# Three waits on the previous group's chain in GpSimd's gather queue of a two-layer graph network

## Chip, cores and metric

One Trainium2 chip, one core. The time is that of the device, in microseconds (us), of one execution of the whole kernel; three executions before the change are given.

## What is computed

6250 nodes with 128 features, 200,000 edges sorted by their target `dst`. Two layers, each added to its input:

```python
edge_index = jnp.stack([src, dst])
h = jnp.maximum(_layernorm(x, axis=-1), 0.0)
x = x + _L0_gnn_ref(h, edge_index, W, att_src, att_dst, bias)
h = jnp.maximum(_layernorm(x, axis=-1), 0.0)
x = x + _L1_gnn_ref(h, edge_index, edge_attr_128, We, be, W1, b1, W2, b2)

def _L0_gnn_ref(...):                       # graph attention, 4 heads of 32
    xp = (x @ W).reshape(n, H, F)
    e = leaky_relu(a_s[src] + a_d[dst], 0.2)
    m = segment_max(e, dst, num_segments=n)
    e = exp(e - m[dst])
    alpha = e / segment_sum(e, dst, n)[dst]
    out = segment_sum(alpha[:, :, None] * xp[src], dst, n)
    return relu(out.reshape(n, H * F) + bias)

def _L1_gnn_ref(...):
    edge_agg = segment_sum(edge_attr @ We + be, dst, num_segments=num_nodes)
    x_comb = concatenate([x, edge_agg], axis=-1)
    neigh = segment_sum(x_comb[src], dst, num_segments=num_nodes)
    return relu((x_comb + neigh) @ W1 + b1) @ W2 + b2
```

## The kernel before

**Three stretches.** Up to about 93 us the kernel normalises x, projects it, and writes a table `table0` of 144 floats a node to memory. From there to about 2100 us it goes once over the edges in 87 groups (NG) of 2304: 128 partitions x J = 18 slots. The last stretch, to the end, multiplies a stored adjacency matrix with the projected nodes (`item2`, L1234) for the second layer.

**One group.** GpSimd issues 18 indirect DMAs (L796), one for each slot j, each of which gathers 128 rows of `table0` by the edge's source into V[b], one of two buffers in `big` (b is the group's parity). When all 18 have landed (semaphore `gat{b}`), VectorE copies the logits out (L1624), and with that a chain begins that goes to and fro between the engines:

- a running maximum over the sorted edges (L1629), carried across partitions through two transposes (L1124, L1128), a scan (L1637) and a small matmul (L1130) whose end is semaphore `cback_b`;
- VectorE finishes the maxima and splits them into three bf16 parts (L1650 to L1499); 18 matmuls with the one-hot selection matrix, the peak matmuls (L1147), bring the peak of each node together: semaphore `mg_b`;
- VectorE merges them with the peaks of before, computes the shift and splits it (L1675 to L1703); 18 matmuls look the shift up for each edge, the look-up matmuls (L1163): semaphore `look`;
- VectorE and ScalarE form the weights, VectorE multiplies V by them in three thirds (L1728), and TensorE adds up V in three thirds of 12 matmuls each (L1180): semaphore `vm_b`, three a group.

Between these stand other pieces of work, in an order written out by hand on each engine: TensorE's sums over the edge attributes (L1119: 6 and then 30 matmuls), the adjacency matrix of the group (matmuls L1109 and L1111, their evacuation by ScalarE, one-hot marks by VectorE in helper line L1463), and the finish of the group before.

**The queues.** GpSimd's queue holds for each group: a wait for the indices `idx{b}`, then the 18 gathers, with a wait for `vm_b` ahead of j = 0, 6 and 12. That one frees the buffer, which the group two before has filled. SyncE's queue issues, in order, in each group: the store of the sums (L509), of the peaks (L496), the next index load (L448), the next peaks, logits and ranks (L486, L487, L491), the next attributes of 1152 KB (L453, behind the attribute sums), the load of the sums (L502), of x (L505), the stores of the residual (L515) and of the projection (L520), and the adjacency store of 1568 KB for the group before (L526).

All DMAs share the core's 16 engines; gathers come from the software queue, all others from the hardware queue.

A second path for node ranges that the windows of a group don't cover (`extra_item` and what follows it) is not run with these inputs.

Of the kernel before, what the change touches and what calls it, by code (L numbers as in the profile page):

```python
# [51 lines left out]
ROW = 144  # L52
# [29 lines left out]
def gnn_kernel(nc, x, src, dst, attr, W, att_src, att_dst, bias0, We, be, W1, b1, W2, b2, out):  # L82
    ctx = ExitStack()
    with ctx:
        def sb(name, shape, dt=FP32):
            return ctx.enter_context(nc.sbuf_tensor(name, shape, dt))

        def sem(name):
            return ctx.enter_context(nc.semaphore(name))

        def dram(name, shape, dt=FP32):
            return nc.dram_tensor(name, shape, dt, kind="Internal").ap()


        table0 = dram("table0", [N, ROW])
# [101 lines left out]
        idx = [sb(f"idx{b}", [128, J], INT32) for b in range(2)]  # L197
# [102 lines left out]
        def s(name):  # L300
            if name not in S:
                S[name] = sem(name)
            return S[name]
# [390 lines left out]
        def _(pool):  # L694
# [90 lines left out]
            pool.wait_ge(s("row_w"), 5)  # L785
            nc.gpsimd.tensor_tensor(keyr[:, :, :], keyr[:, :, :], hirowf, ALU.add).then_inc(s("row_k"), 1)

            def gather(b, it, rows, table, index, gat, ix, n=None):
                pool.wait_ge(s(f"{ix}{b}"), it * 16 + 16)
                pool.sem_inc(s("g_started"), 1)  # L790
                for j in range(J):
                    if n is not None and j % QUART == 0 and not (isinstance(n, int) and n < 2):

                        pool.wait_ge(s("vm_b"), n * QN + (j // QUART + 1 - 2 * QN))
                        pool.sem_inc(s("g_started"), 1)
                    pool.indirect_dma_start(  # L796
                        out=V[b][:, j, 0:rows], out_offset=None, in_=table,
                        in_offset=bass.IndirectOffsetOnAxis(ap=index[b][:, j:j + 1], axis=0))\
                        .then_inc(s(f"{gat}{b}"), 16)
# [1 line left out]
            pool.wait_ge(s("tab0_out"), 32 * TAB_CHUNKS)  # L801

            def item(n, b, it):
                gather(b, it, ROW, table0, idx, "gat", "idx", n)

            def extra_item(n, b, it):
                gather(b, it, ROW, table0, idx, "gat", "idx", n)
            pool.wait_ge(s("row_k"), 3)
            groups(pool, item)

            def first_item2(n, b, it):
                pool.wait_ge(s("ay_f"), n + (NB - 1))
                gather(b, it + PAST[b], C, table1, idx2, "gat", "idx")
# [1065 lines left out]
```

## Time and profile before

| | |
|---|---|
| median of 3 executions | 2549.82 us |
| lowest, highest | 2548.92, 2551.26 us |
| the profiled execution | 2549.82 us |
| its span, first to last instruction | 2547.9 us |
| mean granted TensorE clock, as a share of full | 0.826 |
| indirect gathers | 1566 in 87 groups, from 93.5 us to 2077.9 us |

A row of the timeline has the start and the duration in us, the engine, the line, the operation with the tiles it writes and reads, and how many instructions it stands for; in brackets the idle time of the engine before it and who ended that. "issue" is idle time in which the engine waited for nothing that the profile shows. A DMA issued by GpSimd counts as busy on GpSimd while its descriptors are made; when its data land shows only at the instruction that waits for them. SPq is the issue of a DMA by SyncE. In the rows below group 39 is the one whose chain begins at 1012.73 us; its last gather is at 1007.47, and the gathers of group 40 begin at 1009.05.

### The profile page before, as it was taken

How to read it: one execution, taken by the hardware profiler on the slowest of the kernel's cores; microseconds unless marked ns; L12 is line 12 of the kernel's file. 1: busy time of each engine (PE TensorE's matmuls, PEld its weight loads, DVE VectorE, ACT ScalarE, POOL GpSimd, SP SyncE). 2: the span in 40 equal slices, each digit the busy share in tenths (PEclk: the TensorE clock that was granted, in tenths of full speed). 3: DMA queues.
4: the chain of work that ended last, by engine and by line, in shares of the span. 5: the costliest groups of instructions: out<-in, count | busy, mean ns of one | idle time of the engine just before them, and what ended most of it. 6: DMA issues, size and time to landing. Idle time of an engine off the chain costs nothing.

```text
span 2547.9 us, 63538 instructions
## 1 busy us (share of the span) xinstructions
PE 1951.9 (77%) x16211; PEld 1620.6 (64%) x16211; DVE 1784.8 (70%) x6198; ACT 1081.5 (42%) x2295; POOL 1527.8 (60%) x1626
## 2 busy tenths in 40 slices
PE   4277777777778777777777777777777776999998
PEld 3266566665666565666566665666566665888887
DVE  7588787887888887888787887888787883111111
ACT  4045555555555554555555555555554552000000
POOL 5467777777777777777777777777777740000000
PEclk9578788787887778877788787887778877999999
DMA  9957677676777677766777677777677757665663
GB/s 178 166 173 230 229 240 239 208 229 224 240 233 219 218 232 239 237 214 222 226 241 238 207 229 225 241 231 218 217 233 239 236 161 263 223 221 209 221 223 125
DMA packets 276907, 560.29 MB, mean 220 GB/s; under 512 B 113395, under 2 KB 211139, under 8 KB 248081
## 3 DMA queue, kind: packets, MB, share of 16 engines
q1 hardware_dynamic: 226763, 444.37, 51.0%
q0 software_dynamic: 50112, 115.56, 19.3%
q8 instruction: 12, 0.20, 0.0%
q14 instruction: 20, 0.16, 0.0%
HBM read 382.53 MB, written 177.22 MB: 220 GB/s over the span
## 4 chain that ended last, share of the span: by engine, by line
PE 44%; POOL 16%; issue 14%; DVE 8%; DMA 7%; ACT 5%; SPq 4%; ACTq 2%; DVEq 0%; POOLq 0%
POOL big L796 16%; PE pv L1119 11%; PE pv L1234 11%; PE pv L1180 7%; PE pt L1234 5%; DMA big<-table,idx 5%; ACT xsb L832 4%; PE pt L1109 3%; PE pa L1109 1%; PE pa L1163 1%; ACTq L885 1%; PE pm L1147 1%; DVE state L1522 1%; PE pm L1128 1%; SPq L465 1%
## 5 line engine op out<-in xcount | busy, mean ns | idle before, releaser
L796 POOL DMA_INDIRECT big<-table,idx x1566 | 1494.5, 954 | 522.8 <-issue 455.8
L832 ACT ACTIVATE xsb<-pt 128x343 f32 x1042 | 477.2, 458 | 669.7 <-PE pt L1111 356.5
L1119 PE MATMUL pv<-big 128*128 128x128 f32 x3132 | 480.1, 317 | 6.6 <-ACT big L832 5.9
L1119 PEld LDWEIGHTS pv<-big 128*128 128x128 f32 x3132 | 445.7, 227 | 36.3 <-issue 21.1
L1109 PE MATMUL pt<-tabb 128*128 128x343 bf16 x1042 | 391.2, 375 | 51.0 <-ACT xsb L832 48.6
L1180 PE MATMUL pv<-big 128*128 128x133 f32 x3132 | 390.7, 279 | 0.0
L1180 PEld LDWEIGHTS pv<-big 128*128 128x128 f32 x3132 | 367.9, 190 | 4.3
L1463 DVE TENSOR_TENSOR tabb<-pc,keyp 128x2064 bf16<-128x2064 bf16 x261 | 318.9, 1222 | 0.0
L1234 PE MATMUL pv<-big,xsb 128*128 128x384 bf16 (+1 forms) x1617 | 278.9, 329 | 18.5 <-DVE big L1765 18.5
L832 ACT ACTIVATE xsb<-pa 128x343 f32 x521 | 238.9, 458 | 90.3 <-ACT xsb L832 63.9
L1234 PEld LDWEIGHTS pv<-big,xsb 128*128 128x128 bf16 (+1 forms) x1617 | 230.2, 147 | 52.2 <-issue 21.1
L1728 DVE TENSOR_TENSOR big<-big,pm 128x768 f32<-128x768 f32 x261 | 233.4, 950 | 26.1 <-ACT pm L832 26.1
L1111 PE MATMUL pt<-tabb 128*128 128x49 bf16 x1041 | 221.5, 213 | 0.0
L1109 PE MATMUL pa<-tabb 128*128 128x343 bf16 x521 | 195.3, 375 | 24.8 <-ACT xsb L832 21.4
L1109 PEld LDWEIGHTS pt<-tabb 128*128 128x128 bf16 x1042 | 113.1, 109 | 133.5 <-ACT xsb L832 84.7
L1624 DVE COPY logit<-big 128x72 f32<-128x72 f32 x87 | 20.5, 235 | 235.7 <-DMA big<-table,idx 235.7
L832 ACT ACTIVATE big<-selb 128x2304 f32<-128x2304 bf16 x87 | 184.1, 2116 | 1.0 <-DVE selb L1463 1.0
L832 ACT ACTIVATE fhT<-pt,b1s 128x128 f32<-128x128 f32 (+1 forms) x49 | 18.0, 367 | 388.2 <-PE pt L1211 388.2
L1147 PE MATMUL pm<-peaks,selb 128*128 128x13 bf16 x1566 | 56.2, 174 | 158.4 <-DVE peaks L1499 158.4
L1778 DVE TENSOR_TENSOR fy<-pa,fxw 128x128 f32<-128x128 f32 (+1 forms) x49 | 14.3, 291 | 227.1 <-PE pa L1218 227.1
L1147 PEld LDWEIGHTS pm<-peaks,selb 128*128 128x128 bf16 x1566 | 48.5, 104 | 190.9 <-DVE peaks L1499 184.8
L1128 PE MATMUL pm<-ident,pre 128*4 128x128 f32 x87 | 27.2, 312 | 169.4 <-ACT thruT L832 115.0
(291 smaller groups left out, 2956.3 us busy)
## 6 DMA issues: line engine op xcount, KB each, us to landing
adj<-xsb SPq DMA_DIRECT2D x87, 1568.0 KB
big<-in_edge_attr_dram SPq DMA_DIRECT2D x87, 1152.0 KB
xsb<-adj SPq DMA_DIRECT2D x33, 1568.0 KB, 6.1
selb<-rel SPq DMA_DIRECT2D x87, 576.0 KB
tabb<-adj SPq DMA_DIRECT2D x16, 1568.0 KB, 6.1
big<-table,idx POOLq DMA_INDIRECT x1566
state<-sums SPq DMA_DIRECT2D x87, 130.5 KB
sums<-state SPq DMA_DIRECT2D x87, 130.5 KB
```

What stands on the lines that cost most here:

```text
L465: sp.dma_start(nodes(sums0, C, ST)[lo:hi], init[lo:hi, :].rearrange("p (a c) -> p a c", a=1).to_broadcast([hi - lo, NT, ST - C]))\
L796: pool.indirect_dma_start(out=V[b][:, j, 0:rows], out_offset=None, in_=table, in_offset=bass.IndirectOffsetOnAxis(ap=index[b][:, j:j + 1], ...
L832: return nc.scalar.activation(out_, in_, func, **kw).then_inc(s(name), 1)
L1109: ins = nc.tensor.matmul(pab[c % 3], ohl[:, c, :], ohk[:, c, 0:KW], start=True, stop=alone)
L1111: ins = nc.tensor.matmul(pab[c % 3][:, 0:NB], ohl[:, (c - 1) % J, :], ohc[:, (c - 1) % J, 0:NB], start=False, stop=True)
L1119: ins = nc.tensor.matmul(sumA[b], SEL[b][:, j, :], AT[b][:, j, :], start=(j == 0), stop=(j == J - 1))
L1128: nc.tensor.transpose(tailT, pre1[:, :, J - 1], ident[:, :]).then_inc(s("tailT_b"), 1)
L1147: ins = nc.tensor.matmul(mg, selH[:, j, :], peaks[:, j, :], start=(j == 0), stop=(j == J - 1))
L1180: ins = nc.tensor.matmul(sumV[b], SEL[b][:, j, :], V[b][:, j, 0:TAB], start=(j == 0), stop=(j == J - 1))
L1234: ins = nc.tensor.matmul(pay[k][0:rows, 0:NK * C], adjT[k][:, 0:rows, h], yb[:, h, :], start=(h == 0), stop=(h == NB - 1))
L1463: return v.tensor_tensor(to.rearrange("p j (w e) -> p j w e", e=2), v_in, at, ALU.is_equal)
L1728: v.tensor_tensor(v4, v4, wps[:, js, :].rearrange("p j (h a) -> p j h a", a=1) .to_broadcast([128, QUART, H, F]), ALU.mult).then_inc(s("vw ...
```

## The change

`gather` gets a parameter `chain`. Where it is set (in `item`, the 87 groups), a new function is called ahead of each gather. It adds a wait, each with an increment of an otherwise unused semaphore, ahead of gather 6 for `cback_b`, ahead of gather 8 for `mg_b` and ahead of gather 11 for `look`, all to the count n, which each reaches when the chain of group n - 1 has passed that point. Group 0 has none of them. The other engines' programs stay as they are.

```diff
+            def yield_to_chain(n, j):
+
+                if isinstance(n, int) and n == 0:
+                    return
+                if j == 6:
+                    pool.wait_ge(s("cback_b"), n)
+                    pool.sem_inc(s("g_started"), 1)
+                if j == 8:
+                    pool.wait_ge(s("mg_b"), n)
+                    pool.sem_inc(s("g_started"), 1)
+                if j == 11:
+                    pool.wait_ge(s("look"), n)
+                    pool.sem_inc(s("g_started"), 1)
+
-            def gather(b, it, rows, table, index, gat, ix, n=None):
+            def gather(b, it, rows, table, index, gat, ix, n=None, chain=False):
...
+                    if chain:
+                        yield_to_chain(n, j)
                     pool.indirect_dma_start(
...
             def item(n, b, it):
-                gather(b, it, ROW, table0, idx, "gat", "idx", n)
+                gather(b, it, ROW, table0, idx, "gat", "idx", n, True)
```

## Rows read from the trace of the kernel before

**Rows 1.** The page: busy time, its share of the span, instructions.

```profile
PE 1951.9 (77%) x16211; PEld 1620.6 (64%) x16211; DVE 1784.8 (70%) x6198; ACT 1081.5 (42%) x2295; POOL 1527.8 (60%) x1626
```

**Rows 2.** The page's costliest groups (busy, mean ns, idle before), and GpSimd's waits.

```profile
L796 POOL DMA_INDIRECT big<-table,idx x1566 | 1494.5, 954 | 522.8 <-issue 455.8
...
L1624 DVE COPY logit<-big 128x72 f32<-128x72 f32 x87 | 20.5, 235 | 235.7 <-DMA big<-table,idx 235.7
...
L796 POOL DMA_INDIRECT big<-table,idx x1566: 938/945/1360, 93.5 to 2076.9; - x196
...
  PE pv L1180: 29.9, 57
```

**Rows 3.** The gathers alone, from group 2's first to group 86's last.

```profile
143.20:2077.90 1934.70, 1460.01 (x1530) 0.80 0.71 227
```

**Rows 4.** Timeline of GpSimd: the end of group 39 and most of group 40.

```profile
1007.47 0.95 POOL L796 DMA_INDIRECT big<-table,idx  x1 [0.30 <-issue]
...
1016.58 0.94 POOL L796 DMA_INDIRECT big<-table,idx  x1 [0.30 <-issue]
...
1019.07 0.94 POOL L796 DMA_INDIRECT big<-table,idx  x1 [0.30 <-issue]
1020.32 1.08 POOL L796 DMA_INDIRECT big<-table,idx  x1 [0.30 <-issue]
...
1030.45 0.94 POOL L796 DMA_INDIRECT big<-table,idx  x1 [0.30 <-issue]
```

**Rows 5.** Timeline of VectorE and TensorE: the chain of group 39.

```profile
1012.73 0.22 DVE L1624 COPY logit<-big 128x72 f32<-128x72 f32 x1 [2.20 <-DMA big<-table,idx]
...
1019.65 0.94 DVE L1670 TENSOR_SCALAR selb<-selb,ranko 128x2304 bf16<-128x2304 bf16 x1
...
1016.43 0.38 PE L1130 MATMUL pm<-ident,tails 4*128 4x4 f32 x2 [0.57 <-DVE tails L1637]
...
1019.74 0.65 PE L1147 MATMUL pm<-peaks,selb 128*128 128x13 bf16 x18 [2.09 <-DVE peaks L1499]
...
1022.90 0.65 PE L1163 MATMUL pa<-node,selb 128*128 128x24 bf16 x18
```

**Rows 6.** Last gathers of groups 19 and 20, their adjacency stores, L1624 of both.

```profile
552.48 0.94 POOL L796 DMA_INDIRECT big<-table,idx  x1 [0.30 <-issue]
...
575.07 0.94 POOL L796 DMA_INDIRECT big<-table,idx  x1 [0.30 <-issue]
...
553.82 0.33 SPq L526 DMA_DIRECT2D adj<-xsb  x1
...
574.87 0.33 SPq L526 DMA_DIRECT2D adj<-xsb  x1
...
556.34 0.22 DVE L1624 COPY logit<-big 128x72 f32<-128x72 f32 x1 [2.79 <-DMA big<-table,idx]
...
581.81 0.22 DVE L1624 COPY logit<-big 128x72 f32<-128x72 f32 x1 [5.67 <-DMA big<-table,idx]
```

**Rows 7.** Groups 0 to 2 and 86, on GpSimd, VectorE and TensorE.

```profile
126.28 0.94 POOL L796 DMA_INDIRECT big<-table,idx  x1 [0.30 <-issue]
...
143.20 0.94 POOL L796 DMA_INDIRECT big<-table,idx  x1 [4.56 <-PE pv L1180]
...
2076.95 0.95 POOL L796 DMA_INDIRECT big<-table,idx  x1 [0.30 <-issue]
...
2082.20 0.22 DVE L1624 COPY logit<-big 128x72 f32<-128x72 f32 x1 [4.20 <-DMA big<-table,idx]
...
132.95 0.63 PE L1147 MATMUL pm<-peaks,selb 128*128 128x13 bf16 x18 [2.19 <-DVE peaks L1499]
...
2088.09 0.63 PE L1147 MATMUL pm<-peaks,selb 128*128 128x13 bf16 x18 [1.67 <-DVE peaks L1499]
```

**Rows 8.** A wait of GpSimd for the value matmuls.

```profile
460.70 2.97 PE L1180 MATMUL pv<-big 128*128 128x133 f32 x24
...
463.10 0.95 POOL L796 DMA_INDIRECT big<-table,idx  x1 [0.96 <-PE pv L1180]
```

## The prediction

> **What bounds the kernel now.** I read the first page top down, then the waits of the GpSimd queue, then one period on each engine. No engine is near full [rows 1]. But GpSimd's 60% falls into 78% of the span: nearly all of it is 1566 indirect gathers, 87 groups of 18, between 93.5 and 2077 us [rows 2]. The costliest group says 954 ns for one gather, and nearly all of GpSimd's idle time is "issue", 455.8 of 522.8 us, in which it waits for nobody [rows 2]: 0.30 us between two gathers [rows 4]. So a gather costs 1.25 us of GpSimd and a group at least 18 x 1.25 = 22.5 us. From 143.20 to 2077.9 us there are 1530 gathers, 85 groups: 1934.7 / 85 = 22.76 us a group [rows 3]. GpSimd itself is therefore the pacemaker of the grouped part. Only 29.9 us of its idle time go to TensorE [rows 2]. VectorE confirms it from the other side: it waits 235.7 us over the 87 groups for the gathers to land [rows 2]. It is not VectorE's chain that is late, it is the data.
>
> Whatever removes waits elsewhere can thus win little here: even with no stall and no stretched gather a group takes 22.5 us, 0.26 us less than now, 22 us in all. Whatever makes GpSimd wait costs up to its full length.
>
> **The change.** Nothing is removed. In each group n the queue of GpSimd gets three waits (with a semaphore increment each) for the chain of group n-1: ahead of gather 6 for cback, ahead of gather 8 for the peak matmuls (mg), ahead of gather 11 for the look-up matmuls. The six sequencer instructions I cost at nothing: the present waits ahead of gathers 6 and 12 have the same form, and the gap ahead of gather 6 (1016.58) is the same 0.30 us as elsewhere [rows 4]; what hides them is the 0.95 us for which the previous gather runs. Lower bound 0, upper bound, if the cover were gone, the 0.6 us by which the sequencer's 0.87 us (below) exceeds a plain gap.
>
> What is queued behind a waiting gather is every later gather, and for the last of them VectorE waits (L1624), with it the whole chain of group n, which in turn releases the waits in group n+1. This makes a loop, and its length can be read:
>
> - **tail**, from the start of gather 8 to the end of gather 17: 1019.07 to 1031.39, 12.3 us; 12.2 without the one stretched gather. I take 12.25 [rows 4].
> - **landing** L, from the end of gather 17 to L1624: 2.92 us in group 19, 4.31 in group 39, 5.80 in group 20 [rows 4 to 6]. In group 86, the last, it is 4.30 [rows 7]. Over the 85 groups from 2 to 86 the mean is 4.0 and the least 2.8.
> - **chain** M, from L1624 to the end of the mg matmuls: 1012.73 to 1020.39, 7.66 us [rows 5]. In the last group 2082.20 to 2088.72, 6.52 us [rows 7]; the values between lie at 6.5 to 6.7 wherever the chain's predecessor began 23 us or more before, so that ScalarE and VectorE are no longer busy with it. With a longer period I take 6.6.
> - **release** s, from the semaphore to the gather. GpSimd once waited for the first 12 of the value matmuls: 24 began at 460.70 and took 2.97 us, so that the twelfth ends some 1.53 us in, at 462.23; the gather began at 463.10, 0.87 us later [rows 8]. Five more such waits give 0.86 to 0.87.
>
> Today in group 39/40 mg ends at 1020.39 while gather 8 starts at 1019.07. With the wait it would start at 1020.39 + 0.87 = 1021.26, 2.2 us later. The same subtraction has the same sign in each of groups 3 to 86 (3.2 us at most, 0.3 at least, mean 1.5). The two other waits bind less: cback ends at 1016.81, plus 0.87 is 1.1 us after gather 6's 1016.58, but that is swallowed by the mg wait; the look-up ends at 1023.55, plus 0.87 is 1024.42, ahead of gather 11 moved by 2.2 us to 1025.16. So mg sets the loop: period = L + M + s + tail = 4.0 + 6.6 + 0.87 + 12.25 = 23.7 us in place of 22.76. Over 85 groups (0.95 x 85) that is +81 us.
>
> The ramp comes on top. Chain 0 is late: mg of group 0 ends at 133.58, plus 0.87 is 134.45, while gather 8 of group 1 starts at 126.28 now: 8.2 us. Of this 4.3 us replace a stall of 4.56 that GpSimd has anyway ahead of group 2 (143.20 becomes 138.63 + 8.2 + 0.3 = 147.1): +4 us. The tables ahead of 93 us and the adjacency product at the end are not touched.
>
> Sum: the profiled execution took 2549.8 us (span 2547.9 and 1.9 around it), which is also the median of the three; 2549.8 + 81 + 4 = 2635 us.
>
> **The term I trust least is L.** In groups 19 and 20 the same 18 gathers land 2.92 and 5.80 us after the last one. SyncE shows what differs: the 1568 KB adjacency store is issued at 553.82, 1.3 us after the start of gather 17 (552.48), in the first, and at 574.87, 0.2 us before it (575.07), in the second [rows 6]. A gather that is processed behind that store is 2.9 us late. 14 of 84 groups are so. The store is tied to the chain before it: 574.87 is 18.5 us after that chain's L1624 at 556.34 [rows 6], and over all groups the same distance is 18.4 to 20.5 us. With the new wait gather 17 starts M + s + 9 x 1.25 = 6.6 + 0.87 + 11.25 = 18.7 us after it. So chains with an early store always collide (L 5.7), and those with a late store hardly do (L 3 to 3.4). Early ones are about every second group now. After a collision the chains seen had a late store, so two in a row are unlikely; collisions in one group of three give a mean L of 4.0, in one of two 4.5 (2675 us). I keep the present mean, 4.0.
>
> By the Trainium skill, "DMA: Bandwidth & Descriptors", the section comparing software and hardware descriptor generation, each DMA engine takes turns between the queues that the two feed, so a big store should hold a gather up by little. By that rule L would stay near 3 us; the trace's 5.80 against 2.92 disagrees in this place, and the sum goes by the trace. With L of 3.0 the period would be 22.7 us and the time about 2550 us, which is rival 3.
>
> **Rivals.**
> 1. The waits bind, but the collisions nearly vanish, as the longer period keeps the store late. L = 3.2: 3.2 + 6.6 + 0.87 + 12.25 = 22.92, +0.16 x 85 + 4 = +18: 2568 us. For it: a store 19.7 us or more after L1624 lies 1 us behind gather 17's 18.7. Chance 0.22.
> 2. Every group collides: 5.7 + 6.6 + 0.87 + 12.25 = 25.4, +2.65 x 85 + 4 = +229: 2779 us. Against it: the late stores just named. Chance 0.10.
> 3. The change does nothing to the time: waits that bind only replace stalls of the 29.9 us and the 0.26 us a group by which GpSimd is above its floor, and L + M settles at 9.6. Within 5 us of 2550. It needs L about 3.0 in all groups, where the store of [rows 6] has to hold up no gather. Chance 0.11.
> 4. Faster. Pausing gathers while VectorE's chain runs spares both engines a conflict. The place is the 0.94 us VectorE operation from 1019.65 (L1670): the gather beside it took 1.08 instead of 0.94 us [rows 4, 5]. The price: all stretched gathers together are 1566 x (954 - 938 ns) = 25 us, of which only those under the wait are saved: with most of the 29.9 us of stalls at best 2525, more likely 2535 us. It decides only if L + M is below 9.6 us, and so needs L below 3.0, as in a few groups only. The chain gains nothing: M is 6.52 in the last group, with no gather beside it [rows 7], and 6.5 to 6.6 in the quickest ones with gathers. Chance 0.17. The Trainium skill, "SBUF — State Buffer", on who interferes with whom, says that VectorE in its two-port modes and GpSimd exclude each other for a whole instruction; here that is worth the 0.14 us of one gather, so its effect is there but small.
>
> My forecast holds 0.40 (2595 to 2680 us). The range 2542 to 2700 us takes in the forecast, rival 1, most of rival 3 and what lies between one and two collisions in three groups; it leaves out rival 2 and most of rival 4. A difference of 0.2%, 5 us, is what a measurement can tell. Faster 0.17, same 0.11, slower 0.72.
>
> **What would show it.** In the changed profile GpSimd's idle time should have a new releaser, the mg matmuls (PE pm L1147), in nearly all groups with about 1 to 3 us each before gather 8; between waits gathers stay at 1.25 us. The distance from mg's end to gather 8 should be 0.87 us. L1624 should wait about as long as now or longer (its landing 3 to 6 us, bimodal by the place of the store), mg come 6.6 us after L1624, and the wait of TensorE's value matmuls for gathers (29.9 us) fall to near nothing. I am wrong if s is much under 0.87 us for these waits, or if the collisions come to one end of their range.

## The result, and the profile after

Three executions took 2647.75 to 2650.3 us, median 2648.06, against 2549.82: the changed kernel takes 1.0383 times as long, with a 95% interval of 1.0369 to 1.0398. Its profiled execution took 2646.4 us, with a span of 2644.6. Lines of the kernel behind the new function have moved by 16: the gathers are L812, the copy of the logits L1640, the cback matmul L1146, the mg matmuls L1163.

The page of the changed kernel, busy time and the two groups of [rows 1] and [rows 2]:

```profile
PE 1961.1 (74%) x16211; PEld 1625.0 (61%) x16211; DVE 1794.5 (68%) x6198; ACT 1084.4 (41%) x2295; POOL 1518.4 (57%) x1626
...
L812 POOL DMA_INDIRECT big<-table,idx x1566 | 1485.1, 948 | 628.2 <-issue 424.4
...
L1640 DVE COPY logit<-big 128x72 f32<-128x72 f32 x87 | 20.2, 232 | 353.9 <-DMA big<-table,idx 353.9
```

Every engine has done the same work in about the same time. What grew is idle time ahead of two lines: GpSimd's gathers, 628.2 us in place of 522.8, and VectorE's copy, 353.9 in place of 235.7. GpSimd's idle time by who ended it (us, times):

```profile
  issue: 424.4, 1340
  PE pm L1146: 87.0, 62
  PE pm L1163: 48.0, 41
...
  PE pv L1196: 20.4, 67
  PE pa L1179: 16.8, 55
```

Two of the three new waits hold GpSimd up: cback (L1146) and mg (L1163). The look-up wait (L1179) and the old one for the value matmuls (L1196) have 0.30 us a time, a plain gap. The first gather of group 2, and the gathers of groups 2 to 86 as in [rows 3]:

```profile
145.88 0.95 POOL L812 DMA_INDIRECT big<-table,idx  x1 [0.30 <-issue]
...
146.00:2174.60 2028.60, 1450.14 (x1530) 0.79 0.69 216
```

2028.6 / 85 = 23.87 us a group in place of 22.76, over 85 groups 94 us; group 2 begins 2.7 us later than before (145.88 against 143.20). Together 97 us, which is the whole difference of the two profiled executions (2646.4 - 2549.8).

The loop can be watched in one pair of groups (L, M, s and tail are the prediction's terms: landing, chain, release, and gathers 8 to 17). VectorE's copy of groups 37, 38 and 39, the adjacency stores, and GpSimd from the last gather of group 38 on, with the last gather of group 39 at the end:

```profile
1008.05 0.25 DVE L1640 COPY logit<-big 128x72 f32<-128x72 f32 x1 [2.68 <-DMA big<-table,idx]
1033.77 0.22 DVE L1640 COPY logit<-big 128x72 f32<-128x72 f32 x1 [5.67 <-DMA big<-table,idx]
1056.17 0.22 DVE L1640 COPY logit<-big 128x72 f32<-128x72 f32 x1 [2.83 <-DMA big<-table,idx]
```

```profile
1026.58 0.33 SPq L526 DMA_DIRECT2D adj<-xsb  x1
1053.20 0.34 SPq L526 DMA_DIRECT2D adj<-xsb  x1
```

```profile
1036.31 0.58 PE L1146 MATMUL pm<-ident,tails 4*128 4x4 f32 x2 [1.48 <-DVE tails L1653]
1039.62 0.65 PE L1163 MATMUL pm<-peaks,selb 128*128 128x13 bf16 x18 [1.63 <-DVE peaks L1515]
```

```profile
1027.04 0.94 POOL L812 DMA_INDIRECT big<-table,idx  x1 [0.31 <-issue]
...
1037.69 0.96 POOL L812 DMA_INDIRECT big<-table,idx  x1 [2.22 <-PE pm L1146]
1038.95 0.95 POOL L812 DMA_INDIRECT big<-table,idx  x1 [0.30 <-issue]
1041.06 0.94 POOL L812 DMA_INDIRECT big<-table,idx  x1 [1.16 <-PE pm L1163]
...
1052.36 0.94 POOL L812 DMA_INDIRECT big<-table,idx  x1 [0.30 <-issue]
```

The adjacency store that meets group 38's gathers (it holds the adjacency of group 36) is issued at 1026.58, 0.46 us ahead of the last gather (1027.04), and the gathers land at 1033.77, 5.8 us after that one's end. The DMA queues show why. First from 1029.5 to 1031.5 us, then from 1032 to 1034, with packets, MB and share of the 16 engines; q0 carries the gathers, q1 the DMAs of the hardware queue, and a packet counts whole where it starts, so that a share can pass 100%:

```profile
q1 hardware_dynamic: 72, 0.90, 106.3%
q0 software_dynamic: 1, 0.00, 0.0%
```

```profile
q0 software_dynamic: 143, 0.36, 58.0%
q1 hardware_dynamic: 23, 0.09, 10.8%
```

For 2 us the store's packets of 12.5 KB have the engines and no gather moves; the gathers' packets go when the store is through. The same holds beyond this group: in the 35 groups whose store is issued no later than 0.1 us after the start of the last gather, the hardware queue moved 833 KB on average between 3 and 5 us after that issue, and the gathers' queue 13 KB.

The chain of group 38 is late, so GpSimd stands idle ahead of gather 6 (2.22 us) and of gather 8 (1.16 us), 0.30 us of each being the plain gap. That moves gather 17 of group 39 to 1052.36, now 0.84 us ahead of the next store at 1053.20, and it lands in 2.9 us. Gather 6 starts 0.80 us after cback's end (1036.89) and gather 8 0.79 us after mg's end (1040.27): the release s. This alternates nearly all through: of the 84 groups 3 to 86, 39 land more than 5 us after their last gather (14 before), groups are 25 and 22.8 us apart in turn, and the means are L 4.20, M 6.69 us. L + M + s + tail = 4.20 + 6.69 + 0.79 + 12.2 = 23.88 us, the pace measured. Gather 8 starts 0.79 us after mg in 82 of 86 groups, and where it does these four follow one another without a hole. So the sum shows that the wait binds nearly always; it says nothing of why L and M have their sizes.

### The profile page after: what moved, and what is told of

The parts are those of the page before. It is cut to its first block, busy times and chain, and to the rows that moved or that the text cites. A ratio compares the mean times of both kernels' runs of the same rounds, so it can differ in the third digit from the quotient of the medians.

```text
span 2644.6 us, 63796 instructions
## 1 busy us (share of the span) xinstructions
PE 1961.1 (74%) x16211; PEld 1625.0 (61%) x16211; DVE 1794.5 (68%) x6198; ACT 1084.4 (41%) x2295; POOL 1518.4 (57%) x1626
## 4 chain that ended last, share of the span: by engine, by line
PE 48%; DMA 14%; issue 11%; DVE 10%; POOL 8%; ACT 4%; SPq 3%; ACTq 1%; DVEq 1%; POOLq 0%
PE pv L1135 14%; DMA big<-table,idx 12%; PE pv L1250 10%; POOL big L812 8%; PE pv L1196 7%; PE pt L1250 5%; PE pt L1125 4%; ACT xsb L848 3%; PE pm L1163 2%; PE pa L1125 2%; PE pa L1179 2%; ACT big L848 1%; DVE state L1538 1%; PE pm L1144 1%; ACTq L901 1%
## 5 line engine op out<-in xcount | busy, mean ns | idle before, releaser
L812 POOL DMA_INDIRECT big<-table,idx x1566 | 1485.1, 948 | 628.2 <-issue 424.4
L1135 PE MATMUL pv<-big 128*128 128x128 f32 x3132 | 486.7, 319 | 6.7 <-ACT big L848 6.7
L1196 PE MATMUL pv<-big 128*128 128x133 f32 x3132 | 390.9, 279 | 0.0
L1196 PEld LDWEIGHTS pv<-big 128*128 128x128 f32 x3132 | 367.9, 190 | 4.4
L1640 DVE COPY logit<-big 128x72 f32<-128x72 f32 x87 | 20.2, 232 | 353.9 <-DMA big<-table,idx 353.9
L1163 PE MATMUL pm<-peaks,selb 128*128 128x13 bf16 x1566 | 56.4, 174 | 158.1 <-DVE peaks L1515 158.1
L1163 PEld LDWEIGHTS pm<-peaks,selb 128*128 128x128 bf16 x1566 | 48.6, 105 | 190.2 <-DVE peaks L1515 183.5
```

The lines of the kernel that those rows point to most:

```text
L812: pool.indirect_dma_start(out=V[b][:, j, 0:rows], out_offset=None, in_=table, in_offset=bass.IndirectOffsetOnAxis(ap=index[b][:, j:j + 1], ...
L1135: ins = nc.tensor.matmul(sumA[b], SEL[b][:, j, :], AT[b][:, j, :], start=(j == 0), stop=(j == J - 1))
L1163: ins = nc.tensor.matmul(mg, selH[:, j, :], peaks[:, j, :], start=(j == 0), stop=(j == J - 1))
L1196: ins = nc.tensor.matmul(sumV[b], SEL[b][:, j, :], V[b][:, j, 0:TAB], start=(j == 0), stop=(j == J - 1))
```

## The experiments

Ratios are to the kernel before, run beside each on the same chip; its median was 2559.2 us in the first four, 2552.9 in the next four and 2554.6 in the rest. The expectations count from 2549.8, so in the first four the ratio is what to hold against them: 2656.1 us there stands for 1.0379 x 2549.8 = 2646.

**One wait alone.** Of the new function one branch is left, so for the first:

```diff
                 if j == 6:
                     pool.wait_ge(s("cback_b"), n)
                     pool.sem_inc(s("g_started"), 1)
-                if j == 8:
-                    pool.wait_ge(s("mg_b"), n)
-                    pool.sem_inc(s("g_started"), 1)
-                if j == 11:
-                    pool.wait_ge(s("look"), n)
-                    pool.sem_inc(s("g_started"), 1)
```

> Of the three waits only the one ahead of gather 6 (cback) is left. Loop theory: from L1624 to the end of gather 17 the way over cback is 3.12 + 0.79 + 14.7 = 18.6 us, so with the landing L a period is L + 18.6; that passes GpSimd's own 22.6 us only after a gather that landed behind the adjacency store (L 5.5, 24.1 us). A stall of about 1.6 us then, in one group of three or four: some +25 us on the kernel before, 2555 to 2595 us. Rival, each wait costs by itself, a third of the loss: 2582 us, with a small idle piece ahead of gather 6 in every group. Rival, the pause beside the chain as such is what costs and one wait is as bad as three: about 2648 us.

Measured: 2590.2 us, ratio 1.0127 (1.0098 to 1.0157).

> Only the wait ahead of gather 8 (mg) is left. Loop theory: period L + 6.6 + 0.79 + 12.2, the same as with all three, since the stall at gather 6 is only the first part of the one that gather 8 has anyway: 2640 to 2652 us, collisions in every second group. Rival, the waits cost by their number: about 2582 us. Rival, cback is the one that costs (GpSimd's idle time names it first): about 2570 us.

Measured: 2656.1 us, ratio 1.0379 (1.0357 to 1.0400), the same as with all three waits.

> Only the wait ahead of gather 11 (look-up matmuls) is left. Loop theory: L + 9.85 + 0.79 + 8.45 = L + 19.1, so it binds only after a landing above 3.5 us, by 2.0 us after a collision; in every second or third group: 2570 to 2630 us. Rival, in the changed kernel this wait never stalled anything and so costs nothing: 2550 us. Rival, waits cost by their number: 2582 us.

Measured: 2619.4 us, ratio 1.0235 (1.0213 to 1.0257).

GpSimd's idle time in the three, cback, mg, look-up:

```profile
  PE pm L1140: 55.5, 36
```

```profile
  PE pm L1157: 125.0, 46
```

```profile
  PE pa L1173: 88.4, 52
```

The mg wait alone makes the whole loss. Neither the number of waits nor the pause as such explains it: one wait costs 1.3, 2.4 or 3.8% by where its loop is closed. The order is that of the loops' lengths without L: 18.6 us over cback, 19.1 over the look-up, 19.7 over mg. The look-up wait, which held nothing up in the changed kernel, is worth 2.4% alone: there the mg wait had done its waiting already. The cback wait's 1.0127 is also what the first rival gave (1.0127 x 2549.8 = 2582 us); but that rival wanted a piece of idle time ahead of every gather 6, and more than 0.4 us of it stands ahead of 34 of 86.

**All three waits, each two gathers later.**

```diff
-                if j == 6:
+                if j == 8:
                     pool.wait_ge(s("cback_b"), n)
...
-                if j == 8:
+                if j == 10:
                     pool.wait_ge(s("mg_b"), n)
...
-                if j == 11:
+                if j == 13:
                     pool.wait_ge(s("look"), n)
```

> All three waits stay, each two gathers later (8, 10, 13). Loop theory: L + 16.1, L + 17.1 and L + 16.6 us, all at or below GpSimd's 22.6 us even with L of 5.5; nothing binds, the time is that of the kernel before within 6 us (2544 to 2556), and any relief of VectorE or GpSimd by a pause would not show as there is no pause. Rival, the instructions of the waits cost: as the changed kernel, 2648 us, or a good part of the 98 us. Rival, being tied to the chain costs wherever the tie sits: over 2600 us.

Measured: 2556.9 us, ratio 0.9994 (0.9984 to 1.0003). The page:

```profile
L812 POOL DMA_INDIRECT big<-table,idx x1566 | 1495.6, 955 | 528.6 <-issue 447.9
```

The instructions of the waits cost nothing that can be measured. A gather takes 955 ns again, as before (954) and not the 948 ns of the changed kernel.

**The mg wait alone, one gather earlier and one later.** `if j == 8:` becomes 7 and 9.

> Only the mg wait, one gather earlier (ahead of 7). Loop theory: the tail is 1.25 us longer, so period L + 6.5 + 0.79 + 13.45; gather 17 now starts 19.8 us after L1624, behind nearly every adjacency store, so L is 5 to 5.5 in nearly all groups: 25.7 to 26.3 us, 2800 to 2850 us. If collisions were not made by the store, only the 1.25 us: about 2755 us. Rival, position does not matter: 2648 us.

Measured: 2821.4 us, ratio 1.1050 (1.1034 to 1.1066). GpSimd's wait, and VectorE's:

```profile
  PE pm L1157: 319.1, 85
...
  DVE logit L1634: 537.7, 86
```

> Only the mg wait, one gather later (ahead of 9). Loop theory: L + 6.7 + 0.79 + 10.95 = L + 18.4, nearly the loop of the cback wait alone (L + 18.6, 1.3% slower): it binds only after a collision: 2570 to 2595 us. If the loss were linear in the position, 1.25 us a group less than 2648: 2542 us, which cannot be as GpSimd's own pace is 22.6 us. Rival, position does not matter: 2648 us.

Measured: 2572.3 us, ratio 1.0079 (1.0064 to 1.0094).

A step of one gather, 1.25 us of tail, moves the time by 171 us on one side and by 77 on the other (the ratios' differences, 0.067 and 0.030, of 2553 us). At 7 every group waits for mg, 79 of 84 have their store issued no later than 0.1 us after the start of their last gather, and the mean L is 5.14 us; 5.14 + 6.52 + 0.79 + 13.45 = 25.9, and 25.86 us was measured. So the 1.25 us of tail bring 106 us, the landings, 0.94 us longer than with the wait at 8, bring 80, and the chain, 0.15 us shorter, gives 13 back.

**The adjacency store held back.** SyncE issues the store of group n - 1, which stands in its queue for group n, only when the gathers of group n + 1 have landed; everything else stays, once in the changed kernel and once in the kernel before.

```diff
                 if not before_first:
+                    if not last:
+                        sp.wait_ge(s(f"gat{1 - b}"), (it + b) * (16 * J) + 16 * J)
+                        sp.sem_inc(s("sp_turn"), 1)
                     store_adjacency(n - 1, 1 - b)
```

> The changed kernel with one more wait in SyncE's queue: the adjacency store (L526) goes out only when all 18 gathers of the next group have landed, so no last gather is processed behind it. Collision theory: L is about 3.0 in all groups, never above 4.5; the loop is 3.0 + 6.7 + 0.79 + 12.2 = 22.7 us, hardly above GpSimd's own 22.6: nearly the whole loss goes, 2540 to 2562 us, though all three waits are still there. Rival, the late landings come from the attribute load or from memory itself: L still goes to 5.5 in every second group and the time stays near 2648 us. Rival, the store is only moved into another's way (ScalarE waits for its buffer, the next gathers): over 2580 us with the wait seen there.

Measured: 2555.8 us, ratio 1.0013 (1.0005 to 1.0022), with all three waits of the change in place. GpSimd's waits, and around one group the last gather, its landing and the store:

```profile
  PE pm L1149: 17.5, 24
  PE pv L1199: 15.6, 51
```

```profile
1013.41 0.94 POOL L815 DMA_INDIRECT big<-table,idx  x1 [0.30 <-PE pv L1199]
```

```profile
1015.97 0.22 DVE L1643 COPY logit<-big 128x72 f32<-128x72 f32 x1 [3.27 <-DMA big<-table,idx]
```

```profile
1016.95 0.34 SPq L526 DMA_DIRECT2D adj<-xsb  x1
```

The gathers land 1.6 us after the last one's end (1014.35 to 1015.97), with the store behind them; over groups 3 to 86 the mean L is 1.93 us and no landing exceeds 3.3. The loop is then 1.93 + 6.65 + 0.79 + 12.2 = 21.6 us, below GpSimd's own pace of 22.76, and of the 98 us lost 3 remain. In the changed kernel the landings above 5 us were the adjacency store's doing.

> The kernel before with the same held-back adjacency store and no other edit. Collision theory: the 14 collisions and the stalls of 1 us two groups after each go; GpSimd runs at its 22.6 us a group: 10 to 15 us less than before, 2535 to 2542 us. Rival, collisions cost nothing here as GpSimd is the pacemaker: 2550 us. Rival, the held-back store is late for ScalarE: more than before.

Measured: between 2546.4 and 2627.3 us in twelve executions, median 2589.4; a miss. Unlike the other kernels this one has no single time, so its ratio means little. Its profiled execution took 2549.3 us, GpSimd at 22.74 us a group with no stall, which is 3 us less than the kernel before and not the 10 to 15 expected. Part of what the missing stalls gave went into the gathers: 1500.8 us in all, 958 ns each, in place of 1494.5 and 954. Two further executions were profiled:

> A further look at the kernel before with the held-back store, whose executions spread from 2546 to 2627 us. If it is a long execution: the collision theory has nothing to say of it; ScalarE late with its buffer would show as an adjacency evacuation waiting for the store (L832's xsb, after adj), GpSimd waiting for the value matmuls by more than 30 us. If it is a short one, 2547 us as in the first look.

> The same once more, for a second chance to see a long execution: same expectation.

Measured: 2606.2 and 2597.3 us. In the short execution first and the long one behind it, who ended GpSimd's idle time and VectorE's wait for the gathers:

```profile
  PE pv L1183: 17.8, 43
...
L1627 DVE COPY logit<-big 128x72 f32<-128x72 f32 x87 | 20.3, 233 | 260.7 <-DMA big<-table,idx 260.7
```

```profile
  PE pv L1183: 96.7, 113
...
L1627 DVE COPY logit<-big 128x72 f32<-128x72 f32 x87 | 21.4, 246 | 212.4 <-DMA big<-table,idx 212.4
```

In the long one L is 4.34 us and M 7.82 (2.25 and 6.68 in the short one), and in 52 groups GpSimd waits ahead of gather 0 for the value matmuls of two groups before, 63 us in all beyond the plain gap: the other loop, over V's buffer, closes. So landings can be late without that store. In these groups the attribute load is issued 17 us and more after the copy (699.96 against a copy at 682.04), just ahead of the last gather (700.24). Its place goes with the landing: over the five profiled executions with the held-back store, the 142 groups in which the load was issued less than 1 us before the start of the last gather have a mean L of 4.8 us, the 103 in which it was 5 us or more have 1.8. That the load makes these landings late, and keeps the chain late, is an inference from this; no run moved it. Nor is it shown why one execution falls into this rhythm and another not.

```profile
682.04 0.22 DVE L1627 COPY logit<-big 128x72 f32<-128x72 f32 x1 [2.35 <-DMA big<-table,idx]
```

```profile
699.96 0.33 SPq L453 DMA_DIRECT2D big<-in_edge_attr_dram  x1
```

```profile
700.24 0.94 POOL L799 DMA_INDIRECT big<-table,idx  x1 [0.30 <-issue]
```

**Waits two gathers later, and the store held back.** Both edits together.

> The waits at 8, 10 and 13 together with the held-back adjacency store. Loop theory: neither binds; GpSimd's own pace is left, 2543 to 2556 us, and in each execution alike if the waits are what keeps the executions of the changed kernel with the held-back store together (2552 to 2561 us) where those without waits spread (2546 to 2627 us). Rival, the spread comes from the held-back store alone: it is here too, up to 2620 us.

Measured: between 2545.2 and 2635.8 us in ten executions, median 2573.1. The spread is here too, so waits that don't bind don't prevent it. With the waits at 6, 8 and 11 and the same store the eleven executions lay between 2552.4 and 2560.9 us; that the waits do this, by holding gathers back when the chain is late, is a guess: in the profiled execution they held GpSimd up for more than a plain gap only once, 10.5 us ahead of gather 6 of group 1, and no long execution of that kernel was seen. No kernel tried is reliably below the one before.

## Why the prediction was right, and where not

Forecast 2635 us in a range of 2542 to 2700, slower with a chance of 0.72; measured 2648.

- **GpSimd as the pacemaker** held: a loop longer than its 22.76 us costs in full, one that is shorter even after a late landing costs nothing (waits two gathers later, ratio 0.9994).
- **The loop through mg** held: gather 8 waits for mg in 82 of 86 groups, and the loop's terms as measured add up to the pace (23.88 us against 23.87; with the wait at 7, 25.90 against 25.86). The mg wait alone is the whole effect.
- **The terms.** Forecast 4.0 + 6.6 + 0.87 + 12.25 = 23.7; measured 4.20 + 6.69 + 0.79 + 12.2. Over 85 groups the landing, 0.2 us longer than forecast, adds 17 us and the chain 8; the shorter release (0.08) takes 7 off and the tail 4, and the ramp was +2.7, not +4. That leaves the 13 us by which 2635 missed. The chain had been read as 6.5 to 6.7 us wherever the one before began 23 us or more earlier; in the trace before, 4 of those 22 take longer, up to 7.29.
- **Collisions.** Landings above 5 us rose from 14 to 39 of 84 groups, between the one in three assumed and one in two (2675 us); two in a row are rare, as argued. The runs confirm the store as their cause in the changed kernel: held back, it takes L to 1.93 us and the loss to 0.1%.
- **That L came so near is partly luck.** More groups collided than assumed (46%), but a late landing took 5.5 us in place of 5.7 and the others 3.05 in place of 3.2; with the prediction's own two values 39 of 84 would have given 4.36 us, 14 us more on the kernel. And the "present mean" of 4.0 that was kept has another make-up, 14 groups at 5.6 us and 70 at 3.7, so that it equals the estimate for one collision in three is chance. The reading of the stores was rough too: in the trace before they come 17.5 to 20.6 us after the chain's copy, and within 19.2 us in 30 of 85 groups, one in three and not every second.
- **The distribution of the stall was wrong.** I expected 1 to 3 us before gather 8 in nearly all groups, with mg as the releaser. Stalls alternate, 2.5 us (41 groups) and 0.3, more of the large ones stands ahead of gather 6, and the releaser named first is cback (87.0 us, mg 48.0). "Swallowed by the mg wait" is true of the sum but not of the place, and cback is not harmless either: alone it costs 1.3%, since a late landing makes its loop bind too.
- **Rival 1** (collisions vanish) did not come: the store did not stay late (17.5 to 20.5 us after the copy, as before). **Rival 2** (all collide) is the kernel with the wait at 7. **Rival 3** failed at its condition, L near 3.0. The rule of the Trainium skill, "DMA: Bandwidth & Descriptors" (the comparison of software and hardware descriptor generation), that a DMA engine takes turns between the two kinds of queue, did not protect the gathers. The trace contradicts what the prediction had drawn from it, that a big store holds them up by little: in group 38 their queue moved nothing for 2 us while the store's moved 0.90 MB, and they landed 5.8 us after the last one's end beside a store issued 0.46 us before it, against 1.6 us with the store held back.
- **Rival 4** (relief) exists in its small size: a gather takes 948 ns on average in place of 954, 9.4 us of GpSimd time in all (1494.5 to 1485.1), as the Trainium skill, "SBUF — State Buffer" (who interferes with whom), lets one expect where VectorE's two-port modes and GpSimd exclude each other; with unbinding waits it is 955 again. Of the gathers above 1 us, 74 before, 53 lie beside L1670; 37 such gathers are left. The same waits that give it cost 98 us. The price had been set too high: of the 29.9 us of GpSimd's waits for the value matmuls, 57 plain gaps of 0.30 us are 17.

## What to carry to other kernels

Before adding a wait to the queue that sets the pace, walk the loop it closes: from the wait's release over the rest of the queue, the landing and the consumer back to the release. If that is longer than the queue's own period the difference is paid every time; if it is shorter even with the slowest landing, the wait is free; one instruction's shift decides. The mean is not enough: alone, the cback wait closes a loop of 3.85 + 18.6 = 22.45 us on average, below the 22.76, and still costs 1.3% through the groups that land late. The term in it most worth reducing is not always compute: here the landing, set by when another queue's large store goes out.

## What the runs showed of the hardware

- A gather whose issue follows a 1568 KB store by a little lands 5 to 6 us after GpSimd is done with it, since its queue stands still until the store is through; with the store held back the mean is 1.93 us. The busy share of the DMA engines over all groups (0.71 before, 0.69 after) tells nothing of that; the bytes of each queue in a window of 2 us do.
- From the end of the releasing matmuls, as the profile models it, to the start of a waiting gather 0.79 us pass; a wait that is fulfilled adds nothing to the 0.30 us gap.
- Under the held-back store the same kernel has two rhythms, about 22.7 and about 23.9 us a group (the long execution above has stretches of both, 23.34 on average; the short one stays between 22.7 and 22.8).
